# A row of its own per partition for the list places without an edge, in a graph attention kernel

## The edit

Each partition p has a spare index, 64 p (`N // P` is 64). The buffer of the pick gets one more element in front, which GpSimd fills once with 64 p, and a vector `less_spare` holds -64 p. The pick now adds -64 p to the candidate before it is multiplied by its 0 or 1, and the sum takes in the element in front. A place with an edge gets column - 64 p + 64 p, its column as before; a place without one gets 64 p. The number of gathers and their sizes are the same.

```diff
-        chosen = sb("chosen", [P, MAX_CHUNK, MAX_SLOTS])
+        chosen = sb("chosen", [P, MAX_CHUNK, 1 + MAX_SLOTS])
+        less_spare = sb("less_spare", [P, 1])
...
+            pool.iota(chosen[:, :, 0], pattern=[[0, MAX_CHUNK]], base=0, channel_multiplier=N // P,
+                      allow_small_or_imprecise_dtypes=True).then_inc(edges_ready, 1)
+            pool.iota(less_spare[:, :], pattern=[[0, 1]], base=0, channel_multiplier=-(N // P),
+                      allow_small_or_imprecise_dtypes=True).then_inc(edges_ready, 1)
...
-                o.then(nc.vector.tensor_tensor(chosen[:, 0:count, 0:S], less_slot[:, first:first + count, 0:S],
+                o.then(nc.vector.tensor_tensor(chosen[:, 0:count, 1:S + 1], less_slot[:, first:first + count, 0:S],
                                                L[:, :, S:S + 1].to_broadcast([P, count, S]), ALU.is_equal))
                 o.settle()
-                o.then(nc.vector.tensor_tensor(chosen[:, 0:count, 0:S], chosen[:, 0:count, 0:S], L[:, :, 0:S], ALU.mult))
+                o.then(nc.vector.scalar_tensor_tensor(chosen[:, 0:count, 1:S + 1], L[:, :, 0:S], less_spare[:, 0:1], chosen[:, 0:count, 1:S + 1],
+                                                      ALU.add, ALU.mult))
                 o.settle()
                 with nc.allow_low_precision(reason="one number of a node among zeros"):
-                    nc.vector.tensor_reduce(idx[:, e0:e0 + count], chosen[:, 0:count, 0:S], AX, ALU.add).then_inc(picked, 1)
+                    nc.vector.tensor_reduce(idx[:, e0:e0 + count], chosen[:, 0:count, 0:S + 1], AX, ALU.add).then_inc(picked, 1)
...
-EDGE_CONSTS = 4 + NTILE
+EDGE_CONSTS = 6 + NTILE
```

## What the kernel has to compute

```python
# x (8192, 128) f32, adj (8192, 8192) int32 with few edges, W (128, 128), a (256, 1)
h = maximum(layernorm(x), 0)
hW = h @ W
e = leaky_relu((hW @ a[:128])[:, None] + (hW @ a[128:])[None, :], 0.2)
valid = (adj > 0) & (hW.sum(axis=1) != 0)[None, :]
att = where(valid, softmax(where(valid, e, -1e9), axis=1), 0)
L = valid.sum(axis=1)
top = att.max(axis=1)
attention = where(att >= 1e-4, att, 0) * L[:, None]
attention = where((top > 1e-4)[:, None], attention, 0)
out = x + elu(hW + attention @ hW)
```

## The kernel as it stood

| what | value |
|---|---|
| time, median of 3 runs | 195.12 us |
| the profiled execution's own time | 196.38 us |
| its span on the slowest core (core 4) | 193.6 us |
| spans of the eight cores | 182.7 to 193.6 us |
| busy PE, DVE, ACT, POOL | 62%, 61%, 60%, 37% |
| DMA: bytes, mean rate | 38.55 MB, 199 GB/s |
| queue of the loads and stores | 6506 packets, 35.81 MB, 54.3% of 16 engines |
| queue of the gathers | 1248 packets, 2.56 MB, 11.4% of 16 engines |
| landing of a gather, min/median/max | 2.5/7.0/14.3 us |

### One profiled run, no edit

How to read it: one execution, slowest core, us unless ns; L and a number is a source line. 1 busy time by engine, 2 the same in 40 slices (tenths; PEclk the granted TensorE clock), 3 DMA queues, 4 the chain that set the end, 5 groups by cost and what they waited for, 6 DMA issues and landing times.

```text
span 193.6 us, 2361 instructions; the slowest of 8 cores (182.7 to 193.6 us)
## 1 busy us (share of the span) xinstructions
PE 119.6 (62%) x544; PEld 63.4 (33%) x546; DVE 117.6 (61%) x592; ACT 116.2 (60%) x173; POOL 70.8 (37%) x128
## 2 busy tenths in 40 slices
PE   0077546667935869305639764888984977896610
PEld 0021111145211233103204422446553755665500
DVE  0048759883856618860525498369889799874060
ACT  6417537699545598228079986499963655674210
POOL 8810006514024677740023770207814076610000
PEclk9999955558585557985675995557899699998755
DMA  5599999999989999999999999642100012101000
GB/s 149 183 322 324 352 353 339 344 323 357 140 306 327 328 334 359 177 255 127 274 337 347 345 240 257 190 207 102 42 17 0 0 35 53 22 21 27 14 21 17
DMA packets 7772, 38.55 MB, mean 199 GB/s; under 512 B 1626, under 2 KB 2778, under 8 KB 3530
## 3 DMA queue, kind: packets, MB, share of 16 engines
q1 hardware_dynamic: 6506, 35.81, 54.3%
q0 software_dynamic: 1248, 2.56, 11.4%
HBM read 37.82 MB, written 0.52 MB: 198 GB/s over the span
## 4 chain that ended last, share of the span: by engine, by line
DMA 59%; DVE 18%; issue 7%; ACT 5%; PE 4%; SPq 2%; POOL 1%; another core or an unknown queue 0%; DVEq 0%; ACTq 0%; POOLq 0%
DMA adj_ring<-adj 59%; ACT mask_ring L638 3%; DVE work L929 2%; DVE work L938 2%; DVE V L798 2%; PE bank L1245 1%; DVE bn L914 1%; DVE work L951 1%; ACT work L678 1%; PE bank L1251 1%; SPq L481 1%; DVE diag L959 1%; DVE pos L971 1%; PE bank L1232 1%; DVE mv L917 1%
## 5 line engine op out<-in xcount | busy, mean ns | idle before, releaser
L638 ACT ACTIVATE mask_ring<-adj_ring,neg_half 128x2048 bf16<-128x2048 int32 x33 | 65.6, 1997 | 46.7 <-DMA adj_ring<-adj 42.9
L1149 PE MATMUL bank<-mask_ring,pack_w 128*128 128x512 bf16 x132 | 54.1, 549 | 28.0 <-ACT mask_ring L638 28.0
L604 POOL DMA_INDIRECT work<-x,idx x39 | 40.1, 1027 | 47.1 <-DVE idx L908 34.9
L1149 PEld LDWEIGHTS bank<-mask_ring,pack_w 128*128 128x128 bf16 x132 | 12.4, 118 | 54.3 <-ACT mask_ring L638 35.3
L798 DVE MAX8 V<-bank 128x8 f32<-128x64 f32 (+2 forms) x72 | 15.6, 281 | 13.9 <-issue 8.3
L613 POOL TENSOR_TENSOR root<-var,power 128x3 f32<-128x3 f32 (+2 forms) x13 | 11.4, 881 | 32.6 <-DVE var L921 32.5
L661 ACT ACTIVATE work<-work,less_mean,root 128x128 f32<-128x128 f32 x39 | 16.2, 480 | 3.4 <-POOL less_mean L616 3.3
L1222 PE MATMUL bank<-xT,w_z 128*128 128x384 f32 (+2 forms) x26 | 15.1, 672 | 0.0
L1147 PE MATMUL bank<-cell_no,cell_w 3*128 3x512 bf16 x18 | 9.5, 530 | 9.0 <-ACT mask_ring L638 9.0
L1232 PE MATMUL bank<-diag,work 127*128 127x127 f32 (+2 forms) x78 | 12.4, 298 | 2.3 <-DVE work L951 1.5
L1232 PEld LDWEIGHTS bank<-diag,work 127*128 127x128 f32 x78 | 11.5, 213 | 5.2 <-issue 2.4
(11 more groups left out here) (152 smaller groups left out, 201.7 us busy)
## 6 DMA issues: line engine op xcount, KB each, us to landing
adj_ring<-adj SPq DMA_DIRECT2D x32, 1024.0 KB, 27.6
adj_ring<-adj_heavy SPq DMA_DIRECT2D x1, 1024.0 KB, 6.6
work<-x,idx POOLq DMA_INDIRECT x39, 7.0
x_own<-x_rows SPq DMA_DIRECT2D x1, 576.0 KB, 18.3
out<-x_own SPq DMA_DIRECT2D x7, 63.5 KB
w_sb<-w SPq DMA_DIRECT2D x1, 64.0 KB, 5.8
out<-x_own SPq DMA_DIRECT2D x1, 59.0 KB
a_sb<-a SPq DMA_DIRECT2D x2, 0.5 KB, 7.1
```

The lines of the kernel that those rows point to most:

```text
L604: pool.indirect_dma_start(out=G[:, e, :], out_offset=None, in_=x[:, :], in_offset=bass.IndirectOffsetOnAxis(ap=idx[:, e:e + 1], axis=0), b ...
L638: nc.scalar.activation(mask_ring[:, q % RING, :], adj_ring[:, q % RING, :], ACT.Sign, bias=neg_half[:, 0:1]).then_inc(act_mask, 1)
L1149: last = nc.tensor.matmul(bank, pack_w[:, c * (QC // CELLS) + k, :], of_bank(mask_ring[:, q % RING, k * CELLS:(k + 1) * CELLS], bk), start ...
```

## On the chip

Run time went down by 8.0%.

The kernel after the change takes 179.93 us (median of 4 runs, 179.02 to 181.39) against 195.8 us (194.55 to 196.94) for the kernel before. The ratio is 0.9199, 95% interval 0.9056 to 0.9342: faster by 8.0%.

The account below looks back on a forecast made before the run. The adjacency stream was taken to bound the slowest core; two thirds of the 9.7 us lost in its dips would go, so 195.1 - 6.5 = 188.6 us, 8 times in 10 between 182.5 and 194.5 us.

Parts of the forecast that it names:

- The bound: On the slowest core, one load of the adjacency stream is 59% of the chain; speeding it up moves everything behind it.
- The tail behind the stream: After about 125 us the slowest core does engine work that the change hardly touches.
- The dips as reads held up on one row, behind the last list of a tile: Stream dips to 84 to 119 GB/s follow each tile's last list, whose reads of row 0 queue; 128 rows mostly remove them.
- On eight cores: The places without an edge in the last lists all fetch row 0, on eight cores.
- The sum: Four slices of the adjacency stream below 350 GB/s lose 9.7 us; two thirds, 6.5 us, is removed and reaches the end.
- One third was then held back for other limits: Of 9.7 us only two thirds is gained, since gathers keep their share and masks and VectorE's fixed order then limit.
- The cost of the pick: 13 picks with one element more on each reduction, at 217 ns per instruction of this size, add under 0.5 us.
- The two small fills of GpSimd: Two small iotas before the stream matters take about 0.2 us, in slack.
- The way to the other side: 128 rows at a stride of 64 collide in memory worse than row 0: about 198 us; slower by over 1%: 0.07.

## Review

### Why the prediction was right in direction and too small

**Main cause.** Places without an edge made many descriptors (single reads of 512 bytes) of one gather read the same row of x. Those reads held each other up: the packets of the gathers took 18.7 us x 16 engines during the stream on core 4, and 8.6 with different rows. While they ran the rate of the adjacency stream fell to about a third and less of its 350 GB/s (119, 88 and 84 GB/s), though its own packets took no longer (103.0 us x 16 engines before, 102.5 after), and the stream sets the end. With the new pick left in place and all such places on one other row (4096), the kernel took 193.3 us (ratio 0.9805, 0.9572 to 1.0039); with 128 different rows it took 179.9 us (0.9199, 0.9056 to 0.9342), at the same number of packets and bytes.

**The bound: right.** The adjacency load was 59% of the chain before, and what the stream gained reached the end. Over the eight cores the stream became 127.8 - 116.2 = 11.6 us shorter and the span 188.4 - 174.7 = 13.7 us. The tail behind the stream, which the change was said hardly to touch, became 2.1 us shorter; what shortened it was not separated.

**The dips as reads held up on one row, behind the last list of a tile: right.** Before, core 4 moved 88 and 119 GB/s in the four microseconds from 50 us, behind the last list of tile 0, which was issued at 45.16 us; after, that list went out at 41.42 us, and the four microseconds from 46 us moved 311 and 352 GB/s. Tile 0 of this core has 175 places without an edge, 47 in its fourth list and all 128 of its fifth, so both of those gathers read row 0 many times. The packets of the fourth and fifth gather took 1.86 and 1.84 us x 16 engines before and 0.37 and 0.33 after, and the longest gather packet, eight rows of 512 bytes, took 4.8 us before and 2.0 us after on that core.

The Trainium skill, "DMA: Bandwidth & Descriptors", section "Queues, rings and completion order", says that a DMA engine takes turns between its queues and finishes a whole packet of one before it serves the next. By that rule a slow gather packet keeps the loads of its engine waiting, and the trace agrees: on core 4 the stream is 16.8 us shorter, 10.1 us of it less time in gather packets, while load packets take the same (103.0 and 102.5 us).

**"On eight cores": only in part.** The prediction held that eight cores meet on row 0. With a row of its own for each core the time was still 190.4 us, so the repeats of one core by themselves make most of the cost; the gathers' share (8.4%, between 10.0% with one common row and 6.2% with different rows, one profile each) suggests that a row common to all adds to it.

**The sum: wrong, and this made the miss.** It added up what slices of 4.84 us moved less than 350 GB/s and took two thirds of that as gain. Two terms failed.

1. The stream's loss was taken from four slices, at 140, 177, 255 and 127 GB/s: 9.7 us. Four later slices, 240, 257, 190 and 207 GB/s at 111 to 131 us, were left out, as if masks and the ring limited there. They lack 110, 93, 160 and 143 GB/s against 350, which by the same rule is 7.0 us. Together 16.7 us; the stream of this core became 16.8 us shorter. That the two agree so closely is in part chance, since the stream after the change runs at 333 GB/s on this core from 16 to 112 us and not at 350, and over the eight cores it gained 11.6 us. The four slices follow the gathers of tiles 3 and 4 and belong to the same cause: they are gone with different rows, and back (275, 262, 221, 275 GB/s on this core) with all such places on row 4096. In the last of them the DMA engines were half idle (a share of 0.53 from 120 us to the end of the stream at 134.3 us, against 0.83 in the last 14.3 us of the stream after), and this idle time went with the rest.
2. One third was then held back for other limits. That was wrong: what the stream gained, 11.6 us in the mean, reached the end of the span. The DMA engines' idle time, which would have shown another limit, fell as well (10.3 to 4.2 us on core 4), probably because a mask waits for all 16 parts of its load, and ScalarE's wait for the adjacency went from 42.9 to 21.8 us. With both terms mended the forecast is 195.1 - 16.7 = 178.4 us, near the 179.9 measured. It holds for the slowest core of that profile and not for each core; that the slowest gained most helped: the eight spans lay 10.9 us apart before and 4.5 us after.

**The cost of the pick: small, as said, but under-sized.** It was put under 0.5 us; the sum with an element more went from 221 to 224 ns, but the instruction that adds and multiplies takes 286 ns where the plain product took 221, 0.85 us over 13 picks. It does not show in the time: with the new pick and all such places on row 4096 the ratio to the kernel before was 0.9805 (0.9572 to 1.0039), not above 1. The two small fills of GpSimd took 0.16 and 0.15 us, against the 0.2 us named.

**The way to the other side: not there.** Rows at a stride of 64 cost nothing extra: with adjacent rows the ratio was 0.9161 (0.9022 to 0.93), with the stride 0.9199.

**What stays open.** How much of the cost with one common row comes from the other cores: the ratios of the kernels with one common row and with one row per core, 0.9805 and 0.9713, have overlapping intervals. Whether row 0 costs more than row 4096: it was also the row of 174 real edges, and with row 0 in the first five tiles alone the ratio was 1.0013 (0.9948 to 1.0077), which overlaps too. Why the DMA engines stood idle more often while gathers were slow was argued and not tested. Where in the memory the reads queue was not measured.

### What to carry to other kernels

When an indirect gather is padded, let the padding fetch rows that differ: a few are nearly enough (four rows brought the time from 193.3 to 183.0 us, 128 rows to 179.9). Look for the damage not at the gather, for which VectorE waited 0.7 us in all, but in the rate of whatever streams beside it: a low rate at a full DMA share a few microseconds behind a gather. And when such dips are added up, add all of them up to the end of the stream, and ask for evidence before a part is held back for other limits.

### What the runs showed of the hardware that was not expected

- Reading one row many times is far from free, though each read has only 512 bytes: with some 850 such places per core (764 to 901 of 4,992), some 515 of them in the first five tiles, the packets of the gathers took 15.6 us x 16 engines during the stream in place of 8.6.
- The effect goes by how many reads share a row: four rows in place of one, so at most 32 reads of a list on a row in place of up to 128, took away about four fifths of the extra share of the gathers' queue.
- Some cores are spared without an evident cause. With all places on row 4096, in the profiled run, cores 0 and 1 had spans of 180.2 and 177.6 us and gather shares of 7.8% and 8.5%; the other six had 187.1 to 191.3 us and 9.6 to 11.2%. It is not that row: in runs of the kernel before other cores were spared, cores 2 and 3 in its profile (183.8 and 182.7 us, the others 189.2 to 193.6), and core 1 in another run (179.8 us, six others 191.1 to 193.8). With different rows the spread shrank to 4.5 us. No run here explains who is spared.
- With different rows the stream ran at 331 to 336 GB/s on every core at once, as the mean from 16 to 112 us. The Trainium skill, "HBM Reference", section "Specifications (TRN2)", puts the share of a core at about 358 GB/s when both cores of a pair stream; the trace agrees, with that mean 6 to 8% below it and single windows at 344 to 356 GB/s.
